# A graph-attention kernel whose last two duos are worked off in another order

## The edit

Only `ending` is touched, on all five engines; the number of matmuls, of vector operations, of loads and of stores stays the same. TensorE computes the scores of duo 62 and those of graph 0 of duo 63 right after the values of duo 62, and moves the values of duo 63 and the projection of duo 58 behind the contexts of duo 59; some products go to other PSUM banks. VectorE writes four masked scores with few operations between, and the sums with x (`residual`) come later in its list. ScalarE has the exponentials of duos 61 and 62 in a row, with the values of duo 63 near its end. GpSimd has `biased_x` behind `normalised`, the last two at its very end. The queue has each transpose ahead of the stores of older duos.

```diff
--- before.py
+++ after.py
@@ -308,19 +308,17 @@
                 store(1, 58)
                 load_residual(62)
                 turn(0, 61)
+                turn(1, 61)
+                turn(0, 62)
                 store(0, 59)
-                turn(1, 61)
+                turn(1, 62)
                 store(1, 59)
                 load_residual(63)
-                turn(0, 62)
                 store(0, 60)
+                turn(0, 63)
                 store(1, 60)
-                turn(1, 62)
-                turn(0, 63)
-                store(0, 61)
                 turn(1, 63)
-                store(1, 61)
-                for u in range(62, DUOS):
+                for u in range(61, DUOS):
                     for i in range(2):
                         store(i, u)
 
@@ -491,13 +489,6 @@
                     contexts(1)
 
             def ending():
-                def value(i, u):
-                    if u == 62:
-                        wait(pe, y_ready, 2 * 57 + 1 + i)
-                    else:
-                        wait(pe, v_ready, 2 * 62 + 1 + i)
-                    value_product(ps_m[:, i, 0:FEAT], i, u % RING, (v_ps, 1))
-
                 def projection(i, u, to):
                     wait(pe, ct_lo_ready, u + 1)
                     projection_product(to[:, 0:FEAT], i, u % 2, (proj_ps, 1))
@@ -507,51 +498,53 @@
 
                 def context(i, u, to):
                     wait(pe, turned[u % 2][i], 8 * (u - u % 2) + 16)
+                    wait(pe, v_ready, 2 * u + 1 + i)
                     last = context_products(to, i, u % RING)
                     if i == 1 or u == 63:
                         last.then_inc(ct_ps, 1)
 
-                value(0, 62)
-                value(1, 62)
-                wait(pe, qk_out, 191)
-                projection(0, 58, ps_qk[:, 0, :])
+                for i in range(2):
+                    wait(pe, y_ready, 2 * 57 + 1 + i)
+                    value_product(ps_m[:, i, 0:FEAT], i, 62 % RING, (v_ps, 1))
                 wait(pe, qk_out, 192)
-                projection(1, 58, ps_qk[:, 1, :])
                 scores(0, 62, ps_s[:, 0, :, :])
                 scores(1, 62, ps_s[:, 1, :, :])
-                value(0, 63)
-                value(1, 63)
-                wait(pe, y_ready, 2 * 58 + 2)
                 scores(0, 63, ps_qk)
                 wait(pe, masked, 2 * 62 + 1)
                 scores(1, 63, ps_s[:, 0, :, :])
                 wait(pe, masked, 2 * 62 + 2)
                 for i in range(2):
                     context(i, 59, ps_s[:, 1, i, :])
+                for i in range(2):
+                    wait(pe, v_ready, 2 * 62 + 1 + i)
+                    projection(i, 58, ps_m[:, i, :])
                 wait(pe, masked, 2 * 63 + 1)
                 for i in range(2):
                     context(i, 60, ps_qk[:, i, :])
-                for i in range(2):
-                    wait(pe, v_ready, 2 * 63 + 1 + i)
+                wait(pe, masked, 2 * 63 + 2)
+                for i in range(2):
+                    value_product(ps_s[:, 0, i, 0:FEAT], i, 63 % RING, (v_ps, 1))
+                for i in range(2):
+                    wait(pe, y_ready, 2 * 58 + 1 + i)
                     projection(i, 59, ps_m[:, i, :])
-                wait(pe, masked, 2 * 63 + 2)
-                for i in range(2):
-                    projection(i, 60, ps_s[:, 0, i, :])
-                for i in range(2):
-                    context(i, 61, ps_s[:, 1, i, :])
+                wait(pe, ct_lo_ready, 61)
+                for i in range(2):
+                    context(i, 61, ps_qk[:, i, :])
+                for i in range(2):
+                    projection(i, 60, ps_s[:, 1, i, :])
+                wait(pe, ct_lo_ready, 62)
+                for i in range(2):
+                    context(i, 62, ps_qk[:, i, :])
                 for i in range(2):
                     wait(pe, y_ready, 2 * 59 + 1 + i)
                     projection(i, 61, ps_m[:, i, :])
                 for i in range(2):
-                    context(i, 62, ps_qk[:, i, :])
-                for i in range(2):
+                    context(i, 63, ps_s[:, 0, i, :])
                     wait(pe, y_ready, 2 * 60 + 1 + i)
-                    projection(i, 62, ps_s[:, 0, i, :])
-                    context(i, 63, ps_s[:, 1, i, :])
-                for i in range(2):
-                    wait(pe, y_ready, 2 * 61 + 1 + i)
+                    projection(i, 62, ps_s[:, 1, i, :])
+                for i in range(2):
                     wait(pe, ct_lo_ready, 64 + i)
-                    projection_product(ps_m[:, i, 0:FEAT], i, 1, (proj_ps, 1))
+                    projection_product(ps_qk[:, i, 0:FEAT], i, 1, (proj_ps, 1))
 
             slots(pe, slot, ending, weights)
 
@@ -699,7 +692,7 @@
                 def last_upper_context(i):
                     wait(act, ct_ps, 64 + i)
                     wait(act, proj_ps, 2 * 61 + 2)
-                    activation(ct_hi[:, 1, i, :, :].rearrange("p a n -> p (a n)"), ps_s[:, 1, i, 0:FEAT], ACT.Copy
+                    activation(ct_hi[:, 1, i, :, :].rearrange("p a n -> p (a n)"), ps_s[:, 0, i, 0:FEAT], ACT.Copy
                                ).then_inc(ct_hi_ready, 1)
 
                 def exponentials(i, u):
@@ -715,32 +708,32 @@
                     activation(parts[:, u % 2, i, 0, :], s[:, buffer(u % RING), i, :, :].rearrange("p h n -> p (h n)"), ACT.Copy
                                ).then_inc(parts_hi, 1)
 
-                def v_upper(i, u):
+                def v_upper(i, u, bank):
                     wait(act, v_ps, 2 * u + 1 + i)
                     wait(act, ct_ps, u - RING + 1)
-                    activation(v_hi[:, u % RING, i, :], ps_m[:, i, 0:FEAT], ACT.Copy).then_inc(v_hi_ready, 1)
+                    activation(v_hi[:, u % RING, i, :], bank[:, 0:FEAT], ACT.Copy).then_inc(v_hi_ready, 1)
 
                 upper_probs(1, 60)
                 exponentials(0, 61)
-                v_upper(0, 62)
-                v_upper(1, 62)
+                for i in range(2):
+                    v_upper(i, 62, ps_m[:, i, :])
                 exponentials(1, 61)
+                exponentials(0, 62)
                 upper_probs(0, 61)
-                exponentials(0, 62)
+                exponentials(1, 62)
+                upper_probs(1, 61)
                 upper_context(59, ps_s[:, 1, :, :])
-                v_upper(0, 63)
-                v_upper(1, 63)
-                upper_probs(1, 61)
-                exponentials(1, 62)
-                upper_context(60, ps_qk)
                 upper_probs(0, 62)
                 exponentials(0, 63)
+                upper_context(60, ps_qk)
                 upper_probs(1, 62)
                 exponentials(1, 63)
-                upper_context(61, ps_s[:, 1, :, :])
                 upper_probs(0, 63)
+                upper_context(61, ps_qk)
+                upper_probs(1, 63)
+                for i in range(2):
+                    v_upper(i, 63, ps_s[:, 0, i, :])
                 upper_context(62, ps_qk)
-                upper_probs(1, 63)
                 last_upper_context(0)
                 last_upper_context(1)
 
@@ -1008,12 +1001,12 @@
 
                 def last_lower_context(i):
                     wait(dve, ct_hi_ready, 64 + i)
-                    tt(ct_lo[:, 1, i, :, :].rearrange("p a n -> p (a n)"), ps_s[:, 1, i, 0:FEAT],
+                    tt(ct_lo[:, 1, i, :, :].rearrange("p a n -> p (a n)"), ps_s[:, 0, i, 0:FEAT],
                        ct_hi[:, 1, i, :, :].rearrange("p a n -> p (a n)"), ALU.subtract).then_inc(ct_lo_ready, 1)
 
-                def lower_v(i, u):
+                def lower_v(i, u, bank):
                     wait(dve, v_hi_ready, 2 * u + 1 + i)
-                    tt(v_lo[:, u % RING, i, :], ps_m[:, i, 0:FEAT], v_hi[:, u % RING, i, :], ALU.subtract).then_inc(v_ready, 1)
+                    tt(v_lo[:, u % RING, i, :], bank[:, 0:FEAT], v_hi[:, u % RING, i, :], ALU.subtract).then_inc(v_ready, 1)
 
                 def lower_probs(i, u):
                     wait(dve, parts_hi, 2 * u + 1 + i)
@@ -1030,48 +1023,47 @@
                                                    in1=x_res[:, u % RING, i, :], op0=ALU.mult, op1=ALU.add
                                                    ).then_inc(y_ready, 1)
 
+                lower_probs(1, 60)
                 maxima(1, 61)
-                lower_probs(1, 60)
-                lower_v(0, 62)
+                masked_scores(0, 62, ps_s[:, 0, :, :])
                 reciprocals(0, 61)
-                lower_v(1, 62)
-                residual(0, 58, ps_qk[:, 0, :])
-                residual(1, 58, ps_qk[:, 1, :])
-                masked_scores(0, 62, ps_s[:, 0, :, :])
+                masked_scores(1, 62, ps_s[:, 1, :, :])
                 maxima(0, 62)
-                masked_scores(1, 62, ps_s[:, 1, :, :])
+                for i in range(2):
+                    lower_v(i, 62, ps_m[:, i, :])
+                masked_scores(0, 63, ps_qk)
```

(71 more changed lines are left out.)

## The computation

```python
h = jnp.maximum(_layernorm(x, axis=-1), 0.0)
q, k, v = heads(h @ Wq + bq), heads(h @ Wk + bk), heads(h @ Wv + bv)
scores = jnp.einsum('bhqd,bhkd->bhqk', q, k) / np.sqrt(64)
probs = jax.nn.softmax(scores + jnp.where(adj, 0.0, -9e15)[:, None], axis=-1)
ctx = jnp.einsum('bhqk,bhkd->bhqd', probs, v)
out = x + (merge(ctx) @ Wf + bf)
```

## The kernel as it stood

| | |
|---|---|
| median of 3 runs | 942.59 us (941.02 to 945.87) |
| profiled execution, its own time | 939.24 us |
| its span in the profile | 937.4 us |
| granted TensorE clock, mean | 0.998 |
| PE busy | 898.2 us (96%) |
| DVE busy | 766.8 us (82%) |
| ACT busy | 755.4 us (81%) |
| POOL busy | 552.4 us (59%) |

### One profiled run, no edit

How to read it: one execution, slowest core, us unless ns; L and a number is a source line. 1 busy time by engine, 2 the same in 40 slices (tenths; PEclk the granted TensorE clock), 3 DMA queues, 4 the chain that set the end, 5 groups by cost and what they waited for, 6 DMA issues and landing times.

```text
span 937.4 us, 25570 instructions
## 1 busy us (share of the span) xinstructions
PE 898.2 (96%) x8653; PEld 524.2 (56%) x8653; DVE 766.8 (82%) x1308; ACT 755.4 (81%) x2246; POOL 552.4 (59%) x557
## 2 busy tenths in 40 slices
PE   3988999999999999999999999999999999999985
PEld 1444656555556555565655555655556565556653
DVE  5877888888888888888888888888888888878783
ACT  4678888888888888888888888888888888887782
POOL 4556656665565665565666556566556566643461
PEclk9999999999999999999999999999999999999999
DMA  8447787887677797677788767788766778867367
GB/s 243 108 102 152 144 173 182 186 197 159 158 159 174 173 204 174 147 170 168 176 185 195 161 157 162 168 179 204 170 160 155 173 175 188 191 137 140 96 154 162
DMA packets 375047, 156.18 MB, mean 167 GB/s; under 512 B 324185, under 2 KB 375010, under 8 KB 375010
## 3 DMA queue, kind: packets, MB, share of 16 engines
q1 hardware_dynamic: 374992, 155.70, 73.3%
q10 hardware_dynamic: 18, 0.00, 0.0%
HBM read 54.99 MB, written 25.17 MB: 86 GB/s over the span
## 4 chain that ended last, share of the span: by engine, by line
PE 88%; DMA 4%; DVE 3%; SPq 2%; ACT 1%; issue 1%; POOL 0%; ACTq 0%; DVEq 0%
PE ps_qk L338 38%; PE ps_m L338 37%; PE ps_s L394 7%; PE ps_s L383 3%; DMA pt<-parts 2%; PE ps_qk L383 2%; PE ps_m L383 2%; DMA ht<-h_parts 1%; DMA w_raw_k<-in_L_gnn_Wk 1%; DMA x_res<-in_x 0%; SPq L236 0%; ACT s L708 0%; SPq L212 0%; SPq L221 0%; DVE parts L912 0%
## 5 line engine op out<-in xcount | busy, mean ns | idle before, releaser
L1149 POOL TENSOR_TENSOR s<-s,inv_sums 128x768 f32<-128x768 f32 x122 | 179.3, 1469 | 232.7 <-DVE inv_sums L857 231.2
L604 ACT ACTIVATE s<-s,neg_max 128x128 f32<-128x128 f32 x732 | 282.4, 389 | 4.9 <-DVE neg_max L876 4.9
L338 PE MATMUL ps_m<-w_hi_v,ht 128*128 128x384 f16 x768 | 197.7, 326 | 0.0
L338 PE MATMUL ps_qk<-ht,w_hi_q 128*128 128x512 f16 x576 | 173.0, 382 | 8.8 <-DVE w_lo_q L758 3.4
L338 PE MATMUL ps_qk<-ht,w_hi_k 128*128 128x512 f16 x576 | 171.9, 380 | 0.0
L1141 POOL TENSOR_TENSOR x_res<-x_res,out_bias 128x768 f32<-128x768 f32 x60 | 110.3, 1838 | 59.2 <-DMA x_res<-in_x 59.1
L604 ACT ACTIVATION_READ_ACCUMULATOR s<-s,neg_max 128x1 f32 x732 | 138.2, 189 | 0.0
L338 PE MATMUL ps_m<-w_lo_v,ht 128*128 128x384 f16 x384 | 125.2, 326 | 0.0
L338 PE MATMUL ps_m<-w_hi_f,ct_hi 128*128 128x384 f16 x366 | 119.9, 328 | 3.4 <-DVE ct_lo L1006 2.0
L338 PE MATMUL ps_m<-w_lo_f,ct_hi 128*128 128x384 f16 x366 | 119.9, 328 | 0.0
L338 PE MATMUL ps_m<-w_hi_f,ct_lo 128*128 128x384 f16 x366 | 119.8, 327 | 0.0
(11 more groups left out here) (134 smaller groups left out, 1861.0 us busy)
## 6 DMA issues: line engine op xcount, KB each, us to landing
x_in<-in_x SPq DMA_DIRECT2D x128, 192.0 KB, 2.9
x_res<-in_x SPq DMA_DIRECT2D x128, 192.0 KB, 2.7
out<-y SPq DMA_DIRECT2D x120, 192.0 KB, 2.2
adj_in<-in_adj SPq DMA_DIRECT2D x32, 64.0 KB, 2.2
pt<-parts SPq DMA_TRANSPOSE x128, 3.8
out<-x_res SPq DMA_DIRECT2D x8, 192.0 KB, 2.7
ht<-h_parts SPq DMA_TRANSPOSE x64, 4.0
w_raw_q<-in_L_gnn_Wq SPq DMA_DIRECT2D x1, 576.0 KB, 5.4
```

Of the source, the lines that this page charges most:

```text
L338: last = mm(psum, parts_a[a](i), parts_b[b](i), start=n == 0, stop=n == len(todo) - 1)
L604: last = activation(s[:, buffer(ku), i, hd, :], s[:, buffer(ku), i, hd, :], ACT.Exp, bias=neg_max[:, ku, i, hd:hd + 1], accum_out=sums[:, ...
L1149: nc.gpsimd.tensor_tensor(s[:, buffer(ku), i, :, :], s[:, buffer(ku), i, :, :], inv_sums[:, ku, i, :].unsqueeze(2).to_broadcast([128, HEAD ...
```

## Timing with the edit

New time over old: 0.9924, so faster.

The changed kernel takes 935.71 us in the median (932.68 to 936.49, 5 runs), the kernel before 942.59 (941.02 to 945.87, 5 runs): a ratio of 0.9924, 95% interval 0.9902 to 0.9945, or 6.9 us less. In a later comparison the ratio was 0.9931 (0.991 to 0.9951). The profiled execution took 934.84 us with a span of 933.0.

The account below looks back on a forecast made before the run. TensorE bounds the body, the last probabilities, held back by order, the ending. 9 to 10 us less at the last transpose, against a 1.5 us projection and two older sums: net about 8, less 1, giving 935.5 us, range 932 to 939.5.

Parts of the forecast that it names:

- the body is bound by TensorE and untouched: Body, before the ending: TensorE sets the time there and the change does not touch it; no gain claimed.
- the ending is set by the last probabilities: Ending: TensorE waits; the last transpose, issued at 926.12 and taking 4.52 us, sets the end.
- GpSimd's wait for a load: Ending, GpSimd: 6.00 us idle for x of duo 63 delays both its normalisations; the second ends near 913 instead of 922.35.
- the exponentials would end near 911 us: Ending, ScalarE: six sets, some 14 us of work spread from 892.02 to 914.78, have their last near 911.
- early scores: Ending: all masked scores come early after the change, part of the walk to exponentials ending near 911; no separate size.
- the last transpose goes out at about 916 instead of 926.12: Ending, queue: the last transpose of probabilities is issued some 9 to 10 us earlier, by the new lists with old durations.
- one projection of duo 62, 1.5 us, would stand behind the last context: End of TensorE's list: half of a pair like that of 3.05 us now follows the last context, against the gain.
- TensorE's lower clock after pauses: Ending, TensorE: slower clock after pauses; shares one microsecond taken off the gain with transposes that crowd each other.
- The strongest way to the other side: Ending, queue: duo 58's stores delay duo 61's transposes, kernel near 948 us; chance of over 0.5% slower 0.04.
- crowded transposes: Ending, queue: transposes crowd each other; shares one microsecond taken off the gain with TensorE's lower clock.

## Afterwards

### Why the prediction was right

The forecast was 935.5 us with a range of 932 to 939.5, and 935.71 was measured. The outcome has one main cause: the last softmax probabilities of the kernel were held up by list order on three sides at once (GpSimd, the queue, and TensorE with ScalarE and VectorE), and the change removes all three. From the first exponential of the ending, the last transpose of probabilities went out 26.07 us later instead of 34.10. Put into the kernel before by itself, GpSimd's new list brought nothing (ratio 0.999, 95% interval 0.9974 to 1.0006), the queue's cost 2.2 us (944.86 against 942.64), and those of TensorE, ScalarE and VectorE together cost 8.4 us (951.07). GpSimd and queue together brought 2.9 us, all of it 6.9.

The chain of waits of the kernel before shows what stood ahead of its last transpose (start us, us, what):

```profile
917.71 4.93 DMA pt<-parts
...
922.69 0.71 PE ps_qk L394 x18
...
923.42 0.82 ACT ct_hi L696
...
924.27 0.77 DVE ct_lo L1006
...
925.14 0.96 DVE parts L1020
...
926.12 4.52 DMA pt<-parts
```

That is the second transpose of duo 62, issued behind two stores, then the context of duo 62 on TensorE, its upper and lower parts on ScalarE and VectorE, and only then the lower part of the last probabilities. GpSimd is not in it here: it had ended the last normalisation at 922.35 us.

- That the body is bound by TensorE and untouched, and that the ending is set by the last probabilities: right. From the first exponential to the last sum with x the kernel after takes 6.06 us less in the profile (36.37 against 42.43), against 6.9 in the medians.
- That GpSimd's wait for a load, ahead of the last two normalisations, is what holds the last transpose: wrong as the one cause. That wait was there (6.00 us), and the normalisations now end 20.8 us into the ending instead of 30.3. But with GpSimd's list alone changed, duo 63 was normalised by 919.54 us and the last transpose still went out at 927.03, since the probabilities stood behind the context of duo 62 on ScalarE and VectorE, and that context, through the context and the projections of duo 61, behind a transpose that the queue issued after a store. With the new lists of GpSimd and the queue in place, moving the last probabilities ahead of that context let the last transpose go out 2.55 us earlier. Undone in the changed kernel, GpSimd's list costs 9.3 us (945.01): its wait is felt only when the other two no longer hold the probabilities.
- That the exponentials would end near 911 us with the ending's first at 892.02: right. They span 18.93 us instead of 22.76, which puts the end at 910.95 on the old time axis. That early scores matter fits, but is argued by elimination: with the new lists of GpSimd and the queue, and the late steps of the others in the new order too, but the old order of scores and exponentials, the kernel took 939.59 us, and its second transpose of duo 62 went out 4.85 us later than in the changed kernel (22.89 against 18.04 us into the ending).
- That the last transpose goes out at about 916 instead of 926.12: 2 us too early; 919.77 measured is 918.09 on the old axis. VectorE had the last probabilities ready at 917.79 us, but the queue had a store of duo 60 to issue first (918.58), and VectorE wrote the sum for it only then (917.71 to 918.31). With the loads of x of duo 63 and the stores of duo 60 moved behind the transposes, the last transpose went out 24.12 us into the ending instead of 26.07. And the transpose before it, that of the first graph of duo 63, took 6.30 us from issue to landing behind those loads and the first of these stores, and 3.8 without them. Together the last sum came 1.2 to 1.7 us earlier (34.64 us into the ending, against 35.84 and 36.37 in two profiles of the changed kernel).
- That one projection of duo 62, 1.5 us, would stand behind the last context: right. From the last context to the last sum the changed kernel takes 5.15 us (924.92 to 930.07), the kernel before 3.77 (930.68 to 934.45): 1.38 more. What the prediction left out is that the other projection of duo 62 stands ahead of the last context, which so starts some 0.7 us after its transpose has landed. The last context starts 7.44 us earlier, 31.22 us into the ending instead of 38.66, and 7.44 less 1.38 is the 6.06 measured.
- That TensorE's lower clock after pauses would cost something in the changed kernel: it did not; its granted clock is 1.00 from 895 to 930 us. It was the kernel before whose clock fell: its TensorE paused four times for 1.42 to 1.99 us from 903 to 917.5 us, and from 917 to 921 us its granted clock was 0.59 in the mean, where 0.5 is the level of 1.2 GHz and 1.0 that of 2.4. The pair of projections of duo 61, in this stretch, took 4.43 us (917.51 to 921.94) and takes 3.11 in the kernel after (917.88 to 920.99). In this one profile that cost the end nothing, since the context behind them waited for a transpose that landed at 922.64. But the mean clock of the span was 0.993 to 0.998 in all 86 runs of the kernel before in the later comparisons, and 0.998 or 1.000 in those of the changed kernel; the runs of the kernel before at 0.995 took 942.65 us in the mean (29 runs), those at 0.998 took 941.38 (16). By that slope the clock goes with some 1 to 2 of the 6.9 us, an estimate; no run holds the clock fixed. The Trainium skill, "TensorE: Matmul & The Clock Gate", section "A second HAM failure mode: psum-queue depth-cycling", says of another kernel that frequent short idle times between groups of matmuls sent its clock back and forth; the trace of the kernel before agrees, with no pause over 2 us ahead of the fall.
- The strongest way to the other side, that stores of duo 58, waiting for late sums, hold the transposes of duo 61: it did not happen there; the first of these goes out 10.75 us into the ending instead of 11.59. The mechanism is real all the same: with the queue's old list in the changed kernel, later stores do it, and the time is 944.39 us.

The forecast came out because its terms were read off a walk through all five lists together; the single wait that it named as the cause gave nothing by itself. The size is in part luck. The forecast took 9 to 10 us at the last transpose and gave back 1.5 for the projection and 1 for crowded transposes and the clock. Measured were 8.0 us at the issue of the last transpose and 7.4 at the last context, of which the projection took back 1.4: an end that is 6.1 us earlier in this pair of profiles, where the forecast had 7 and the medians 6.9.

### What to carry to other kernels

When a stage has several in-order lists with semaphores between them, a new order is to be judged as a whole: here each part alone was worth nothing or cost up to 8.4 us, and undoing either of two parts cost some 9. An in-order queue that carries both stores and transposes needs its list changed whenever the engine that feeds the stores changes its order, or the late stores hold the early transposes. Look past the wait that the chain shows to the next one behind it, by moving the released work on with the old durations, before calling the first one the cause.

### What the runs showed of the hardware

Two things had not been expected. A transpose of probabilities took 3.69 us behind one store, in the kernel with GpSimd's list alone, and 6.30 us in the kernel after, behind two stores and two loads issued in the 3.1 us before it. The Trainium skill, "DMA: Bandwidth & Descriptors", section "Queues, rings and completion order", says that each DMA engine takes up the descriptors of one issuer in order; the trace agrees: with the loads of x of duo 63 and the stores of duo 60 moved behind, the same transpose took 3.8 us. The one after it, with a single store between the two, took 4.5 us and then 4.3.

And TensorE's clock can fall without a long pause. The rows (stretch, its us, TensorE's busy us and count of matmuls, granted clock, DMA share, GB/s) are of the kernel before, of the kernel after, and of the one with the new lists of GpSimd and the queue and with the last probabilities and the context of duo 62 first, in this order:

```profile
915.00:920.00 5.00, 3.01 (x26) 0.68 1.27 258
```

```profile
915.00:920.00 5.00, 3.25 (x49) 1.00 1.00 198
```

```profile
915.00:920.00 5.00, 0.69 (x18) 0.85 1.02 225
920.00:925.00 5.00, 4.38 (x29) 0.50 1.09 238
```

In the last the clock stands at its half level, 1.2 GHz, from 920 to 925 us, behind pauses of 2.92 and 3.56 us: the projections of duo 61 took 4.77 us there. In the kernel before the mean is 0.68 behind pauses of at most 1.99 us. The kernel after had pauses of 1.14, 1.80 and 1.67 us, and shorter ones, from 905 to 923 us and kept the full clock, so the length of the single pause does not tell the two apart; what does is not shown.
